# Sums behind the turned maxima, gates awaited later and first casts on VectorE in the 64-wide-head attention, with unrolled linear-attention and gated stages

## The chip, the cores and the metric

The program runs on one core of a Trainium2 chip. TensorE (PE) multiplies and transposes into PSUM, VectorE (DVE) and ScalarE (ACT) work on PSUM and SBUF, GpSimd (POOL) on SBUF alone, and SyncE (SP) issues transfers. The metric is the device time of one execution in microseconds: the median of the runs is compared. A profile is taken of one execution of its own.

## What is computed

`x` holds 32 sequences of 128 tokens of 128 numbers, `cond` one row of 128 per sequence. Four layers follow one another. The change touches the third and the attention of the fourth:

```python
# third layer: linear attention, 16 heads of 8, then a gated projection
xn = layer_norm(x, norm_g, norm_b)
q = softmax((xn @ Wq + bq).reshape(B, T, H, dh), axis=-1)      # over the 8 of a head
k = softmax((xn @ Wk + bk).reshape(B, T, H, dh), axis=1)       # over the tokens
v = (xn @ Wv + bv).reshape(B, T, H, dh)
ctx = jnp.einsum('bnhd,bnhl->bhdl', k, v)
y = jnp.einsum('bnhd,bhdl->bnhl', q, ctx).reshape(B, T, D)
h = layer_norm(y, sn_g, sn_b) * (1.0 + scale) + shift           # scale, shift from cond
x = x + cond[:, None] * (silu(h) @ out_W + out_b)
# fourth layer, attention: 16 heads of 64
x = x + g_msa * attention(modulate(layernorm(x), sh_msa, sc_msa), W_qkv, W_out, b_out)
```

## The kernel before

Tokens stay in SBUF as `tokens` (`m.x`), one sequence per 128x128 tile, tokens on the partitions. Each layer is one or two stages, and a barrier of all engines stands between stages. Inside a stage every engine has its own program, written out by hand; engines wait for one another on semaphores, and each engine works through its program in order. A stage begins with the deviation of each token from statistics that the stage before has left (`deviation`, L255, on ScalarE; `reciprocal_deviation`, L264, on VectorE).

**Linear attention** (`linear_attention`, L988) takes groups of G = 4 sequences, 8 groups. For a group VectorE normalises the four tiles (`norm`, `normed` at L282), TensorE transposes them (L1159), ScalarE applies gain and bias (`affine`, L1024), TensorE projects keys, queries and values (L1165, L1168, L1172). ScalarE adds the keys' bias (L1028); VectorE adds those of queries and values (L1084, L1088), takes the key maxima and negates them (L1094, L1098), takes the query maxima and subtracts them (L1100, L1103). ScalarE takes the exponentials (L1035, four with sums; L1041). TensorE turns both (L1179, L1184), ScalarE copies them out (L1046, L1049), TensorE forms the contexts (L1192), VectorE scales these with the reciprocal key sums and masks them by head (L1119, one product for each sequence), TensorE forms the results (L1199), VectorE divides them by the query sums into `linear` (L1126) and takes their statistics (`token_stats`, L286). VectorE's step is: queries and values of the next group, sums of this one, the norm of the group after next, maxima of the next, result of this one. Two groups stand in front of a loop (`Fori`) whose body holds two, and two behind it. `ht`, `k_exp`, `q_exp`, `qt`, `ctx` have one buffer each.

**Gated output** (`gated_output`, L1218) starts with a transfer of `cond` to all partitions (L1240). VectorE, before its first normalisation, and GpSimd wait for it. GpSimd multiplies the rows by the output bias (L1249) and adds them to the tokens (L1252). Per group VectorE normalises `linear` (L282), TensorE transposes (L1317), ScalarE takes the silu (L1267), TensorE projects (L1324), VectorE multiplies by the condition (L1290), adds to the tokens (L1295) and takes statistics. It too is a loop with groups in front and behind.

**64-wide heads** (`attention64`, L1342) takes 16 groups of two sequences. SyncE loads the gates, 4 MB, first (L1396). VectorE waits for them ahead of its first instruction:

```python
            reciprocal_deviation(nc, dve, m, s, False)
            dve.wait_ge(s.gates_in, 16)
```

TensorE transposes the normalised tiles (L1585) and projects 8 tiles of queries and keys (L1594) and 4 of values (L1603) into two PSUM banks in turn; ScalarE copies each out (L1446) and then casts queries and keys to bf16 (`high`, L1455). From these come the scores (L1614), whose maxima VectorE takes (L1502). TensorE turns the maxima (`turn_tops`, L1623), VectorE casts them to bf16 (`top_by_head`, L1508), and the scores by key are formed with the maxima taken off (`scores_by_key`, L1634, L1638). ScalarE takes their exponentials, four banks a sequence (L1462). TensorE sums them (`sums`, L1664), VectorE inverts the sums (L1524), SyncE spreads these over partitions (L1409), TensorE weighs the values (`weighted`, L1651), VectorE divides (L1514), TensorE projects out (L1672), and VectorE multiplies by the gate and adds (`residual`, L1528, L1533). In TensorE's step for sequence n the sums of n-1 stand behind the first half of the scores by key of n; the turned maxima of n+1 end the step.

## Time and profile before

| | |
|---|---|
| median of 3 runs (lowest to highest) | 1468.15 us (1467.37 to 1473.26) |
| profiled execution | 1464.03 us, its span 1462.0 us |
| busy in the span | PE 79%, PEld 56%, DVE 56%, ACT 42%, POOL 17% |
| mean granted TensorE clock | 0.929 of full speed |
| stages (us from the span's start) | linear attention from about 681, gated output from about 780, 64-wide attention from about 837 |

The span runs from the first to the last instruction of the profiled execution. PE is TensorE's multiplication, PEld its loading of weights. In a time line, the bracket behind a row tells how long the engine stood idle ahead of it and what it waited for.

### The profile page before, as it was taken

Reading aid. Unit: us, or ns where it says so; the run is one execution under the profiler, and the core shown is the slowest. Engines: PE = TensorE matmul, PEld = TensorE weight load, DVE = VectorE, ACT = ScalarE, POOL = GpSimd, SP = SyncE. Lnnn points to the kernel's source line nnn. Section 1 sums busy time; section 2 is a strip of 40 time slices with the busy share of each in tenths; the row PEclk is TensorE's granted clock in tenths of the full one; section 3 lists DMA queues with packets and bytes.
Section 4 is the critical chain, followed back from the end, with each engine's and each line's share of the span. In section 5 each row is a group of like instructions: output and inputs, shape, how many; then the busy total and the mean of one; then the engine's idle time right before and its main releaser. Section 6 shows DMA issues by size and latency. Waiting matters only on the chain. (4 is left out here: it accounts for less than half of the span.)

```text
span 1462.0 us, 35183 instructions
## 1 busy us (share of the span) xinstructions
PE 1161.9 (79%) x13802; PEld 818.8 (56%) x13802; DVE 815.1 (56%) x1686; ACT 617.5 (42%) x1010; POOL 248.7 (17%) x257
## 2 busy tenths in 40 slices
PE   1499998697589886997653448999999999998588
PEld 1256666464366664555552335666666666665456
DVE  5378888333377776354786714555555555555332
ACT  1244444444355443432442235454444554543153
POOL 4435351111334220010004100000000000000031
PEclk9899999898699998999996668999999999999789
DMA  6443532000544440000001020111111111111101
GB/s 244 92 104 81 115 85 57 2 1 10 132 98 103 101 89 2 1 1 0 1 0 58 26 90 15 45 29 36 36 29 40 32 31 41 29 36 37 29 15 43
DMA packets 38350, 73.69 MB, mean 50 GB/s; under 512 B 8096, under 2 KB 24928, under 8 KB 34656
## 3 DMA queue, kind: packets, MB, share of 16 engines
q1 hardware_dynamic: 38240, 72.13, 19.9%
q8 instruction: 80, 1.31, 0.4%
q14 instruction: 30, 0.25, 0.1%
HBM read 40.59 MB, written 14.73 MB: 38 GB/s over the span
## 5 line engine op out<-in xcount | busy, mean ns | idle before, releaser
L535 DVE TENSOR_REDUCE top<-att_s_ps 128x8 f32<-128x1024 f32 x128 | 156.2, 1220 | 73.2 <-PE att_s_ps L672 73.2
L1524 DVE RECIPROCAL att_recip<-att_sum_ps 128x512 f32<-128x512 f32 x32 | 107.4, 3357 | 62.5 <-PE att_sum_ps L1664 62.5
L1594 PE MATMUL att_m_ps<-att_ht,w 128*128 128x256 f32 x512 | 126.0, 401 | 1.1 <-ACT att_ht L1439 1.1
L457 ACT ACTIVATE att_probs<-att_t_ps,all_masked_cols 128x1024 f32<-128x1024 f32 x64 | 71.3, 1114 | 116.2 <-PE att_t_ps L699 116.2
L455 ACT ACTIVATE att_probs<-att_t_ps,all_masked_cols 128x1024 f32<-128x1024 f32 x64 | 71.3, 1114 | 106.9 <-PE att_t_ps L699 106.9
L1634 PE MATMUL att_t_ps<-att_qk 64*128 64x128 f32 x1024 | 97.8, 309 | 14.9 <-DVE att_top_t L1508 14.9
L1462 ACT ACTIVATE att_probs<-att_t_ps 128x512 f32<-128x512 f32 x128 | 71.4, 599 | 88.9 <-PE att_t_ps L1638 88.9
L1594 PEld LDWEIGHTS att_m_ps<-att_ht,w 128*128 128x128 f32 x512 | 93.0, 196 | 25.3 <-ACT att_qk L1446 6.6
L1446 ACT COPY att_qk<-att_m_ps 128x512 f32<-128x512 f32 x128 | 75.1, 586 | 75.5 <-PE att_m_ps L1594 75.5
L1634 PEld LDWEIGHTS att_t_ps<-att_qk 64*128 64x128 f32 x1024 | 81.3, 191 | 38.8 <-issue 26.8
L1502 DVE TENSOR_REDUCE att_top<-att_s_ps 128x4 f32<-128x512 f32 x128 | 80.1, 668 | 29.4 <-PE att_s_ps L1614 29.4
L963 PE MATMUL mlp_out_ps<-w,mlp_hidden 128*128 128x128 f32 x768 | 89.2, 275 | 0.0
L963 PEld LDWEIGHTS mlp_out_ps<-w,mlp_hidden 128*128 128x128 f32 x768 | 87.6, 192 | 1.4 <-issue 1.4
L711 PE MATMUL att_o_ps<-att_probs,v_pad 128*32 128x128 f32 x2048 | 69.2, 275 | 20.6 <-issue 20.6
L1422 POOL TENSOR_TENSOR tokens<-tokens,att_gated_bias 128x256 f32 (+1 forms) x16 | 11.6, 726 | 431.1 <-DVE att_xn L282 431.1
L1651 PE MATMUL att_num_ps<-att_probs,att_v 128*64 128x128 f32 x1024 | 71.8, 283 | 15.7 <-DVE att_ot L1514 10.9
L718 PE MATMUL att_o_ps<-att_probs,ones 128*32 128x128 f32 x2048 | 81.6, 278 | 0.0
L1514 DVE TENSOR_TENSOR att_ot<-att_num_ps,att_spread 128x512 f32<-128x512 f32 x64 | 44.0, 688 | 66.4 <-DMA att_spread<-att_recip 54.2
L1446 ACT COPY att_v<-att_m_ps 128x512 f32<-128x512 f32 x64 | 37.7, 592 | 98.2 <-PE att_m_ps L1603 98.2
L711 PEld LDWEIGHTS att_o_ps<-att_probs,v_pad 128*32 128x32 f32 x2048 | 52.9, 109 | 41.0 <-issue 25.4
L694 PE MATMUL att_t_ps<-q_stack,k_stack 64*128 64x128 bf16 x1024 | 73.1, 220 | 0.8 <-DVE att_top_t L541 0.8
L1651 PEld LDWEIGHTS att_num_ps<-att_probs,att_v 128*64 128x64 f32 x1024 | 56.1, 139 | 29.3 <-issue 21.6
(235 smaller groups left out, 2306.6 us busy)
## 6 DMA issues: line engine op xcount, KB each, us to landing
att_spread<-att_recip SPq DMA_DIRECT2D x256, 64.0 KB, 2.0
q_scratch<-att_q_parts SPq DMA_DIRECT2D x16, 384.0 KB, 2.7
q_stack<-q_scratch SPq DMA_DIRECT2D x32, 192.0 KB
k_scratch<-att_k_parts SPq DMA_DIRECT2D x16, 384.0 KB, 6.0
k_stack<-k_scratch SPq DMA_DIRECT2D x32, 192.0 KB
q_stack<-q_scratch SPq DMA_DIRECT2D x32, 128.0 KB
k_stack<-k_scratch SPq DMA_DIRECT2D x32, 128.0 KB
gates_l<-gate_scratch SPq DMA_DIRECT2D x1, 4096.0 KB, 12.3
```

The source lines that it names most:

```text
L535: nc.vector.tensor_reduce(top[n % 2][:].rearrange("p (r k) -> p r k", r=2)[:, :, QUAD * half:QUAD * (half + 1)], s_ps[:].rearrange("p (r h ...
L694: nc.tensor.matmul(t_ps[:, BANK * r + T * t:BANK * r + T * (t + 1)], k_stack[p][rows, j, T * b:T * (b + 1)], q_stack[p][rows, j, T * b:T * ...
L711: nc.tensor.matmul(o_ps[32 * c:32 * c + 32, 0:T], v_pad[n // G % 3][:, n % G, h, :], probs[n % 2][:, T * h:T * (h + 1)], start=t == 0, sto ...
L718: last = nc.tensor.matmul(o_ps[32 * c:32 * c + 32, T:2 * T], m.ones8[:, t, :], probs[n % 2][:, T * h:T * (h + 1)], start=t == 0, stop=t == ...
L963: last = nc.tensor.matmul(out_ps[p][:, D * b:D * (b + 1)], hidden[p][:, j, T * b:T * (b + 1)], w[:, w2_at + D * j:w2_at + D * (j + 1)], st ...
L1446: nc.scalar.copy(tile_dst(p, i), m_ps[i % 2][:]).then_inc(free[i % 2], 1)
L1462: nc.scalar.activation(probs[b][:, BANK * c:BANK * (c + 1)], t_ps[c % 2][:], ACT.Exp, scale=SCALE64).then_inc(t_free[c % 2], 1)
L1502: nc.vector.tensor_reduce(top[b][:, DH3 * (c % 2) + QUAD * (c // 2):][:, 0:QUAD], s_ps[c % 2][:].rearrange("p (h k) -> p h k", k=T), AX.X, ...
L1524: nc.vector.reciprocal(recip[:], sum_ps[:]).then_inc(s.recip, 1)
L1594: last = nc.tensor.matmul(m_ps[i % 2][:, C * k:C * (k + 1)], m.w3[:, at:at + 128], ht[:], start=True, stop=True)
L1634: nc.tensor.matmul(t_ps[slot][:, T * t:T * (t + 1)], qk[p][r, 1, j, at], qk[p][r, 0, j, at], start=True, stop=False)
L1651: last = nc.tensor.matmul(num_ps[rows[r], T * t:T * (t + 1)], v[p][:, b, DH3 * h:DH3 * (h + 1)], bank[:, T * t:T * (t + 1)], start=True, s ...
```

## The change

Linear attention: GpSimd normalises the tokens and subtracts the query maxima. Most tiles get a second buffer. The reciprocal key sums no longer scale the contexts but the turned queries, on ScalarE, one activation for each sequence in place of one copy for four; VectorE masks the contexts in one product. The result of a group stands one step later. Aggregated statistics go straight to their place. All steps are written out, without a loop. SyncE loads `cond` here, into a tile that both stages hold. Gated output: ScalarE normalises, with scale and shift per token; two buffers for the transposed tiles; no loop. 64-wide heads: VectorE waits for the gates in each `residual`; VectorE makes the first group's casts tile by tile; the first scores stand ahead of the value projections; the sums of n stand at the end of its step, behind the turned maxima of n+1.

```diff
 def linear_attention(nc, m, io):
+        ht, q, kt, v, k_exp, q_exp, qt, ctx_sb = (pair(n, G * T) for n in ("ht", "q", "kt", "v", "k_exp", "q_exp", "qt", "ctx"))
...
+        @block.sync
+        def _(sp):
+            sp.dma_start(m.cond_rows[:].rearrange("p b d -> p (b d)"),
+                         io.cond.rearrange("b d -> (b d)").partition_broadcast(128)).then_inc(s.cond_in, 16)
+            sp.wait_ge(s.cond_in, 16)
...
+            def turned_queries(g):
+                act.wait_ge(s.qt_mm, g + 1)
+                act.wait_ge(s.k_rec, g + 1)
...
+                for b in range(G):
+                    last = nc.scalar.activation(qt[g % 2][:, T * b:T * (b + 1)], qt_ps[:, T * b:T * (b + 1)], ACT.Identity,
+                                                scale=k_rec[g % 2][:, b:b + 1])
...
+            affine(0)
+            keys(0)
+            key_exps(0)
+            affine(1)
+            query_exps(0)
+            for g in range(NG):                 # ScalarE
+                if g + 1 < NG:
+                    keys(g + 1)
+                turned_keys(g)
+                if g + 1 < NG:
+                    key_exps(g + 1)
+                turned_queries(g)
+                if g + 2 < NG:
+                    affine(g + 2)
+                if g + 1 < NG:
+                    query_exps(g + 1)
...
-                for b in range(G):
-                    last = nc.vector.scalar_tensor_tensor(ctx_sb[:, D * b:D * (b + 1)], ctx_ps[:, D * b:D * (b + 1)],
-                                                          k_rec[:, b:b + 1], m.same_head[:].rearrange("p h d -> p (h d)"),
-                                                          ALU.mult, ALU.mult)
+                nc.vector.tensor_tensor(ctx_sb[g % 2][:].rearrange("p (b d) -> p b d", d=D), ...
...
+            key_tops(0)
+            queries(0)
+            values(0)
+            for g in range(NG):                 # VectorE
+                key_sums(g)
+                query_sums(g)
+                if g + 1 < NG:
+                    key_tops(g + 1)
+                    queries(g + 1)
+                context(g)
+                if g + 1 < NG:
+                    values(g + 1)
+                if g > 1:
+                    stats(g - 2)
+                if g > 0:
+                    result(g - 1)
+            stats(NG - 2)
+            result(NG - 1)
+            stats(NG - 1)
+
+        @block.gpsimd
...
+                for b in range(G):
+                    k = G * g + b
+                    last = nc.gpsimd.tensor_scalar(xn[:, b, :], m.x[:, k, :], m.stats[:, k:k + 1, 0], m.rstd[:, k:k + 1],
+                                                   ALU.subtract, ALU.mult)
...
+                nc.gpsimd.tensor_tensor(by_head(q_less[:]), by_head(q[g % 2][:]), to_head(q_top[:]),
+                                        ALU.subtract).then_inc(s.q_less, 1)
...
+            norm(0)
+            norm(1)
+            subtract_tops(0)
+            norm(2)
+            for g in range(1, NG):
+                subtract_tops(g)
+                if g + 2 < NG:
+                    norm(g + 2)
...
+            transposed(0)
+            project_keys(0)
+            project_queries(0)
+            transposed(1)
+            project_values(0)
+            for g in range(NG):                 # TensorE
+                if g + 1 < NG:
+                    project_keys(g + 1)
+                turn_keys(g)
+                if g + 1 < NG:
+                    project_queries(g + 1)
+                turn_queries(g)
+                context(g)
+                if g + 1 < NG:
+                    project_values(g + 1)
+                if g > 0:
+                    result(g - 1)
+                if g + 2 < NG:
+                    transposed(g + 2)
+            result(NG - 1)

 def gated_output(nc, m, io):
-            dve.wait_ge(s.cond_in, 16)
-            def norm(u):
...
+            nc.vector.scalar_tensor_tensor(shift[:], m.stats[:, :, 0], -1.0, m.rstd[:], ALU.mult,
+                                           ALU.mult).then_inc(s.shift, 1)
...
+            def norm(g):                        # ScalarE
...
+                    last = nc.scalar.activation(yn[g % 2][:, b, :], m.linear[:, k, :], ACT.Identity,
+                                                scale=m.rstd[:, k:k + 1], bias=shift[:, k:k + 1])
...
+            norm(0)
+            norm(1)
+            for g in range(NG):
+                silu(g)
+                if g + 2 < NG:
+                    norm(g + 2)

 def attention64(nc, m, io):
             evacuate(0, 0, 0, NJ + 2 * G3)
-            high(0, 0)
             step(0, 0, True)
...
             reciprocal_deviation(nc, dve, m, s, False)
-            dve.wait_ge(s.gates_in, 16)
...
             def residual(g):
+                dve.wait_ge(s.gates_in, 16)
...
+            def first_high():
+                for i in range(NJ):
+                    dve.wait_ge(free[i % 2], 2 + i // 2)
+                    side, j = i // (NJ // 2), 2 * (i % (NJ // 2))
+                    cast = nc.vector.tensor_copy(qk_high[0][:, side, j:j + 2, :], qk[0][:, side, j:j + 2, :])
...
             norm(0)
+            first_high()
...
                     scores_by_key(n, b, p, 0)
                     if more and b == 0:
                         transposed(g + 1)
-                    if before:
-                        sums(n - 1, 1 - b)
...
                     if before:
-                        weighted(n - 1, 1 - b, p_before, 1, follows)
-                    else:
+                        weighted(n - 1, 1 - b, p_before, 1)
+                    if follows:
                         turn_tops(n + 1, 1 - b)
+                    sums(n, b)
 
             transposed(0)
             project_qk(0, range(NJ))
-            for tiles in v_tiles:
-                project_v(0, tiles)
-            for half in range(2):
-                scores(0, 0, 0, 0, half)
+            scores(0, 0, 0, 0, 0)
+            project_v(0, v_tiles[0])
+            scores(0, 0, 0, 0, 1)
+            project_v(0, v_tiles[1])
             turn_tops(0, 0)
```

## Rows read from the trace of the kernel before

**Rows 1.** Busy time by stage: start:end, length, each engine (instructions), clock, DMA share, GB/s.

```profile
680.00:780.50 100.50, 56.82 (x368) 47.35 (x368) 70.33 (x225) 39.84 (x107) 0.00 (x0) 0.91 0.00 1
780.50:837.50 57.00, 20.26 (x96) 17.73 (x96) 42.25 (x121) 14.94 (x35) 20.78 (x16) 0.62 0.09 37
1000.00:1100.00 100.00, 96.21 (x920) 68.02 (x919) 54.96 (x78) 50.48 (x80) 5.33 (x8) 1.00 0.15 33
```

**Rows 2.** VectorE's time line, linear stage: start, length, engine, line, operation, idle before.

```profile
683.69 0.35 DVE L274 RECIPROCAL rstd<-dev 128x32 f32<-128x32 f32 x1 [2.49 <-ACT dev L261]
...
708.75 0.69 DVE L1126 TENSOR_TENSOR linear<-lin_y_ps,lin_q_rec 128x512 f32<-128x512 f32 x1 [1.25 <-PE lin_y_ps L1199]
...
777.50 0.69 DVE L1126 TENSOR_TENSOR linear<-lin_y_ps,lin_q_rec 128x512 f32<-128x512 f32 x1 [1.25 <-PE lin_y_ps L1199]
```

**Rows 3.** Busy time from the first result of the linear stage to the eighth.

```profile
708.75:777.50 68.75, 42.61 (x296) 36.48 (x294) 54.73 (x175) 28.06 (x79) 0.00 (x0) 0.95 0.00 1
```

**Rows 4.** Groups by line, VectorE, linear stage: busy us, mean ns, idle before.

```profile
L1119 DVE SCALAR_TENSOR_TENSOR lin_ctx<-lin_ctx_ps,lin_k_rec,same_head 128x128 f32<-128x128 f32 x32 | 8.9, 340 | 0.0
L282 DVE TENSOR_SCALAR lin_xn<-tokens,stats,rstd 128x128 f32<-128x128 f32 (+1 forms) x32 | 8.3, 323 | 0.0
...
L1112 DVE RECIPROCAL lin_q_rec<-lin_q_sum 128x64 f32<-128x64 f32 x8 | 4.4, 553 | 0.0
```

**Rows 5.** Groups by line, GpSimd, the whole span.

```profile
L1418 POOL TENSOR_TENSOR att_gated_bias<-gates_l,rows 128x256 f32<-128x256 f32 x16 | 11.7, 729 | 14.7 <-DMA gates_l<-gate_scratch 11.9 <-POOL tokens L1422 2.8
L1249 POOL TENSOR_TENSOR gated_gated_bias<-gated_cond,rows 128x512 f32<-128x512 f32 x8 | 10.3, 1294 | 130.3 <-DMA gated_cond<-in_cond 129.0 <-POOL tokens L1252 1.3
...
L398 POOL CAST att_q_parts<-att_rest 128x512 bf16<-128x512 f32 x16 | 10.2, 636 | 1.0
```

**Rows 6.** Time line, gated stage, VectorE and ScalarE.

```profile
787.62 4.12 DVE L282 TENSOR_SCALAR gated_yn<-linear,stats,rstd 128x128 f32<-128x128 f32 x4 [4.81 <-DMA gated_cond<-in_cond]
...
800.35 0.68 DVE L1290 TENSOR_TENSOR gated_gated<-gated_out_ps,gated_cond 128x512 f32<-128x512 f32 x1
801.07 1.27 DVE L1295 TENSOR_TENSOR tokens<-tokens,gated_gated 128x512 f32<-128x512 f32 x1
801.38 1.51 ACT L1267 ACTIVATE gated_zt<-gated_y_ps,mod_b,mod_a 128x128 f32<-128x128 f32 x4 [2.50 <-PE gated_y_ps L1317]
802.44 0.88 DVE L290 BATCH_NORM_STATS2 gated_bn<-tokens 128x6 f32<-128x128 f32 x4
...
836.92 0.17 DVE L297 COPY stats<-gated_bn 128x8 f32<-128x8 f32 x1
```

**Rows 7.** Groups by line, ScalarE: the normalisation of the first attention.

```profile
L427 ACT ACTIVATE att_xn<-tokens,att_shift,rstd 128x128 f32<-128x128 f32 x32 | 15.2, 483 | 0.6 <-DVE att_shift L484 0.6
```

**Rows 8.** Time line, start of the 64-wide stage.

```profile
850.35 1.03 DVE L282 TENSOR_SCALAR att_xn<-tokens,stats,rstd 128x128 f32<-128x128 f32 x2 [10.46 <-DMA gates_l<-gate_scratch]
...
862.44 0.59 ACT L1446 COPY att_qk<-att_m_ps 128x512 f32<-128x512 f32 x1 [0.28 <-PE att_m_ps L1594]
...
870.28 0.40 PE L1614 MATMUL att_s_ps<-att_qk_high 64*128 64x128 bf16 x8 [4.27 <-ACT att_qk_high L1455]
...
879.30 6.32 PE L1594 MATMUL att_m_ps<-att_ht,w 128*128 128x256 f32 x16 [0.26 <-ACT att_ht L1439]
...
885.88 3.80 PE L1594 MATMUL att_m_ps<-att_ht,w 128*128 128x256 f32 x16
```

**Rows 9.** VectorE's casts of 512 columns in SBUF: shortest, median, longest ns.

```profile
L514 DVE CAST att_k_parts<-att_rest x2: 427/843/1259, 50.0 to 362.6; 128x512 bf16<-128x512 f32 x2
```

**Rows 10.** Waits, 840 to 1340: us in total, times, longest.

```profile
PE att_t_ps L1634 <- DVE att_top_t L1508: 14.5, 31, 0.6
```

**Rows 11.** Time line, one turn of the maxima in the steady part.

```profile
1073.84 1.09 ACT L1462 ACTIVATE att_probs<-att_t_ps 128x512 f32<-128x512 f32 x2 [0.88 <-PE att_t_ps L1638]
1074.76 0.33 PE L1623 MATMUL att_t_ps<-ident,att_top 128*128 128x128 f32 x1
...
1076.95 1.07 PE L1664 MATMUL att_sum_ps<-att_probs,ones 128*32 128x512 f32 x8
```

More of the change, by code:

```diff
@@ L1128, in result, with stats @@
+            def stats(g):
                 dve.wait_ge(s.y, g + 1)
-                token_stats(nc, dve, bn, s.bn, s.stats, m.linear, m.stats, g, G)
-            def step(g, p, more, beyond):
-                if more:
-                    evacuate(g + 1, 1 - p)
-                sums(g)
-                if beyond:
-                    norm(g + 2)
-                if more:
-                    maxima(g + 1, 1 - p)
-                result(g)
-            norm(0)
-            evacuate(0, 0)
-            norm(1)
@@ L1144, in _ @@
-            maxima(0, 0)
-            for p in range(2):
-                step(p, p, True, True)
-            with dve.Fori(1, NG // 2 - 1) as i:
-                for p in range(2):
-                    step(2 * i + p, p, True, True)
-            step(NG - 2, 0, True, False)
-            step(NG - 1, 1, False, False)
+                for b in range(G):
+                    nc.vector.bn_stats(bn[:, b, :], m.linear[:, G * g + b, :]).then_inc(s.bn, 1)
+                dve.wait_ge(s.bn, G * (g + 1))
@@ L1296, in residual @@
[L1296 to L1309 removed]
+                nc.vector.tensor_tensor(group(m.x, g), group(m.x, g), gated[g % 2][:], ALU.add).then_inc(s.x, 1)
```

379 lines of the change are left out of this document (186 added, 193 removed).

## The prediction

> **What bounds the kernel now.** I read first the busy time by stage [rows 1]. In the linear-attention stage (680 to 780.5) no engine is full: VectorE works 70.3 of 100.5 us, TensorE 56.8, GpSimd nothing. In the gated stage VectorE works 42.3 of 57. In the 64-wide-head stage's steady part TensorE is busy 96.2% at the full clock, so there only its few waits can be won. Then the time line of each stage: where it starts, what its first instruction waits for, when it ends. From reciprocal deviation to its last statistics the linear stage takes 95.9 us (684.04 to 779.92: the eighth result ends at 778.19 and 1.73 of statistics follow), and its eight results lie 68.75 us apart from first to last [rows 2]: 9.82 a group. VectorE is busy 54.7 of that stretch, 7.8 a group, at a mean granted clock of 0.95 [rows 3]. The gated stage runs from 782.81, where VectorE begins a 4.81 us wait for the condition rows, to 837.09 [rows 6]: 54.3 us. The 64-wide stage opens with a wait of 10.46 us for the gates, from 839.89, and its first scores wait 4.27 us for ScalarE's casts [rows 8].
>
> The sum is made against the profiled execution, 1464.03 us (span 1462.0 and 2.0 around it); that is 4.1 below the median, 1468.15.
>
> **Linear stage.** VectorE loses, per group, four normalisations (8.3 us over 8 groups, 1.04 a group), the subtraction of the query maxima (0.69, a form like the result's [rows 2]), the copy of the statistics (0.17 like the same copy in the gated stage [rows 6]) and, since k_rec now scales the turned queries on ScalarE, four context products of 0.34 for one of 0.69: by busy time 1.11 for 0.69 [rows 4]. That is 2.3 us of 7.8, so 5.5 of work as a floor; adding up what remains at full duration (seven operations of 0.69 like the result, the reciprocal 0.55, two small ones of 0.17, statistics 0.88 and their aggregation 0.38) gives 7.0, less a little where two follow each other without a wait. Its own read-after-write waits stand between most of them, so I take 6.9. ScalarE gets about 0.9 more (four scaled copies like the silu's 1.51 for one of 0.59) and TensorE stays at 42.6 over seven groups, 6.1: both under 6.9. The unrolling and the second buffers let group g+1's projections, maxima and exponentials run beside group g's products; the result comes one step later. So the step is bound by VectorE, provided that GpSimd keeps up.
>
> GpSimd's new work has no row of its own kind. Bounds from its rows: two-tensor operations take 1.29 us at 512 columns and 0.73 at 256, so 0.45 at 128 on that line; a cast, one tensor, takes 0.64 at 512, so at least 0.16 at 128 [rows 5]. A normalisation is one tensor with two scalars a partition: 0.16 to 0.45 by these rows, with no row above; I take 0.46, the dearer end, and 1.3 for the subtraction. That is 3.1 a group, half of 6.9, so its price shows once, at the start (1.9 against 1.1). It would bind from 1.35 us a normalisation on.
>
> When does the first result end? Now 25.4 us after the deviation (709.44 minus 684.04) [rows 2]. The dearer first normalisation adds 0.8; the key maxima no longer stand behind queries, values and the second normalisation, which takes about 3.1 (kt was ready at about 690, the maxima began at 693.2); the first result now stands at the end of the second step, about 2.3 later. Sum nil: 25.4. Then VectorE has five full steps (34.5), a last step without maxima, queries and values (4), and two statistics with a result between them (about 4): end at 68. I add 1 for semaphore waits that VectorE's sum leaves out: 69 against 95.9, **27 us** gained. Bounds: 66 with a cheap normalisation, 80 with one of about 1.6 us.
>
> **Gated stage.** The rows are loaded in the stage before, beside 69 us of work: the 4.81 goes. VectorE's normalisation goes to ScalarE. ScalarE's form has a row, 0.48 with scale and bias a partition [rows 7]; four overlap like the silu's 1.51 [rows 6], so 3.1 us a group with the silu. From 782.81: shift 0.4, two groups' normalisation 3.2, table load 1.3, silu 1.5, first product 1.9 at half clock: VectorE starts at 8.3. Per group it has 0.68, the addition, 0.88, 0.38 and waits of 0.2: 2.8 us, but 3.4 while GpSimd works, since the addition then takes 1.27 [rows 6]. GpSimd needs 2.9 a group, 23 us: four groups at 3.4, four at 2.8, end at 33; I take 34 against 54.3: **20 us**. If only ScalarE bound, 31; with every activation at full duration, 38.
>
> A point on that contention. The rows show the addition of two SBUF tensors at 1.27 and normalisations at about 1.03 each (4.12 for four) while GpSimd works, but the PSUM product at 0.68 and the statistics at 0.88 for four, with GpSimd busy too. The Trainium skill, "GPSIMD Engine Reference", section 8 (Key points), says that GpSimd shares its SBUF interfaces with VectorE and collides with instructions in a two-port mode or with two SBUF inputs. By that rule the linear stage, whose VectorE instructions read PSUM with one SBUF tensor or one SBUF tensor alone, is not slowed, save the tiny negation; the trace agrees for the two kinds just named. Maxima from SBUF beside GpSimd have no row; that is a rival below.
>
> **64-wide stage, its start.** VectorE normalises at once: 10.46 goes [rows 8]. GpSimd, which needs the gates itself, still waits; the first residual that needs them comes two sequences later, the transfer lands 10.5 after the start, so nothing is late for it. Its first two normalisations took 1.03 beside GpSimd, about 0.6 alone: 0.4. Casts: now the last q/k tile is copied at 863.03 and the first scores start at 870.28, behind four v copies and ScalarE's two casts. VectorE, idle there, casts each tile as it comes, 0.43 to 1.26 us for this form [rows 9] against a tile every 0.87; scores 0.7 after the last copy, 6.6 earlier. So scores start 12.9 after 839.89 instead of 30.4. Then: scores 0.4, two v tiles 1.9, scores, two v tiles 2, turned maxima 0.7 with the cast; scores by key at 18.1. They run from there at the full clock if it holds: now TensorE stood idle from 866 to 870 and its sixteen projections from 879.30 took 6.32, the next sixteen, from 885.88, only 3.80 [rows 8]. In the new order its longest gap there is 1.2 us, so I take the full level: 6.8 from 18.1 to the point that lies at 46.0 now, so 24.9, **21 us** earlier; 17 if the low level stays.
>
> **Sums behind the turned maxima.** In the steady part TensorE waits 31 times, 14.5 us, for the cast of the turned maxima [rows 10]. The sums (1.07) now stand in that hole of 0.4 to 0.6. They need the sequence's last exponential, which ends at 1074.93, while the turned maxima end at 1075.09 [rows 11]; the scores behind them needed it already, so no new dependence, 0.16 of slack. The reciprocal then starts earlier, and the spread transfers and divisions behind it only gain slack. Next late is the wait for the gated product, about 0.3 a pair, which stays: **14.5 us**.
>
> **Sum.** 27 + 20 + 21 + 14.5 = 82.5; 1464.0 - 82.5 = 1381.5 for a profiled run, plus 4.1: 1386.
>
> **The rivals.**
> 1. GpSimd bounds the linear stage: at 2 us a normalisation it needs 9.5 a group, the stage ends near 90, 21 are lost: 1407. For: no row of the kind. Against: four times its two-tensor line. 0.12.
> 2. The sums only move the wait: if the last exponential comes 0.6 us later against the maxima than the 1074.93 row, TensorE waits as long in front of them and 14.5 are lost: 1400. For: 0.16 of slack. 0.10.
> 3. GpSimd and VectorE slow each other in the linear stage as in the addition (1.27 for 0.69, 1.84 times): GpSimd's 3.1 us a step become 5.7, VectorE does 3.1 of its 6.9 in them and loses 2.6 a step, 21 over eight: 1407. For: maxima beside GpSimd have no row. Against: the two rows at 0.68 and 0.88. 0.07. By the skill's rule it does not happen.
> 4. Slower than before: GpSimd again, in one place, but so dear that it eats the other stages' 55 as well. The linear stage would have to last 151; 127 of it for 32 normalisations: from 4.0 us each, nine times my value; at 4.3 it is 1478. 0.03.
> 5. The change doesn't do what it says, the stages start as late as now: to end within 0.5% all but 7 of 82 would have to vanish, which no row suggests: 0.02.
>
> **Numbers.** The forecast 1386 has 0.66, its own range 1374 to 1396. Stage ranges: linear 16 to 30, gated 16 to 23, start 17 to 22, sums 10 to 17; all low 1409, all high 1376. Range 1373 to 1409, which takes in rivals 1 and 2. A measurement here tells about 0.5%, 7 us, from no change. Faster 0.95, same 0.02, slower 0.03.
>
> **What would show it.** Right: results in the linear stage about 7 us apart with VectorE nearly full and the full clock; normalisations on GpSimd under 1 us; no wait for condition rows; first projections of the 64-wide stage some 2 us behind the deviation, its second sixteen at 3.8; no wait of scores by key for the cast, sums in its place. Wrong: GpSimd filling the linear step, VectorE instructions longer there than now, TensorE waiting for the exponentials in front of the sums, or half-clock stretches where now there are none.

## The result, and the profile after

| | before | after |
|---|---|---|
| median of the runs side by side | 1469.24 us (4) | 1385.35 us (4) |
| profiled execution, its span | 1464.03, 1462.0 | 1382.44, 1380.4 |
| linear stage, reciprocal deviation to last statistics | 95.9 | 67.8 |
| gated stage, the same | 54.3 | 32.1 |
| 64-wide stage, reciprocal deviation to the second sixteen projections | 46.0 | 24.1 |
| from there to the end of the span | 576.1 | 565.5 |

A stretch begins where the stage's reciprocal deviation (`rstd<-dev`) ends. The second sixteen projections are those of the second pair of sequences, `att_m_ps<-att_ht,w` x16 at 814.89 below.

The ratio is 0.942, 95% interval 0.940 to 0.944; the forecast was 1386, the range 1373 to 1409. The four stretches gain 28.1, 22.2, 21.9 and 10.6; what lies between and ahead of them costs 1.2, which makes the 81.6 us of the two spans. In this order the prediction had 27, 20, 21 and 14.5.

Busy time by stage, kernel after, columns as in [rows 1], the engines in the order PE, PEld, DVE, ACT, POOL; the third is 100 us of the 64-wide stage's steady part:

```profile
684.78:752.58 67.80, 51.96 (x368) 44.29 (x368) 52.64 (x145) 42.25 (x129) 33.54 (x40) 0.90 0.06 26
708.48:751.26 42.78, 35.18 (x262) 30.43 (x260) 39.06 (x113) 27.84 (x86) 17.86 (x21) 0.96 0.00 1
...
924.00:1024.00 100.00, 95.63 (x930) 67.85 (x925) 56.70 (x82) 50.04 (x80) 5.81 (x8) 1.00 0.14 32
```

The first line is the whole linear stage, the second runs from its first result to the end of its last. VectorE is busy 39.1 of 42.8 us there, 91%; it was 54.7 of 68.75 [rows 3]. TensorE has the same 368 instructions as in [rows 1]; they now lie beside VectorE's.

VectorE's time line in the linear stage, kernel after (start, length, engine, line, operation, idle before):

```profile
684.43 0.35 DVE L274 RECIPROCAL rstd<-dev 128x32 f32<-128x32 f32 x1 [2.50 <-ACT dev L261]
...
708.48 0.69 DVE L1151 TENSOR_TENSOR linear<-lin_y_ps,lin_q_rec 128x512 f32<-128x512 f32 x1 [0.20 <-PE lin_y_ps L1273]
...
730.14 0.69 DVE L1151 TENSOR_TENSOR linear<-lin_y_ps,lin_q_rec 128x512 f32<-128x512 f32 x1
...
737.02 0.69 DVE L1151 TENSOR_TENSOR linear<-lin_y_ps,lin_q_rec 128x512 f32<-128x512 f32 x1
737.62 0.17 DVE L1131 RECIPROCAL lin_k_rec<-lin_k_sum 128x4 f32<-128x4 f32 x1
737.75 0.69 DVE L1135 TENSOR_REDUCE lin_q_sum<-lin_q_exp 128x64 f32<-128x512 f32 x1
...
752.20 0.38 DVE L1160 BATCH_NORM_AGGREGATE stats<-lin_bn 128x2 f32<-128x6 f32 x4
```

Against [rows 2]: results in the steady part lie 6.88 us apart (730.14, 737.02), not 9.82; from 730.14 until the last result, at 750.57, no row of VectorE shows an idle time in front of it, and the next step follows at once. GpSimd's groups by line in this stage, kernel after:

```profile
L1190 POOL TENSOR_SCALAR lin_xn<-tokens,stats,rstd 128x128 f32<-128x128 f32 x32 | 25.0, 793 | 30.2 <-DVE rstd L274 25.5 <-PE lin_x_ps L1218 4.7
L1198 POOL TENSOR_TENSOR lin_q_less<-lin_q,lin_q_top 128x512 f32<-128x512 f32 x8 | 8.6, 1077 | 19.4 <-DVE lin_q_top L1108 19.4
```

A normalisation is 0.79 us, outside the bounds of 0.16 to 0.45 read from [rows 5]; four of them and a subtraction are 4.2 us of a 6.88 us step, so GpSimd's work is hidden behind VectorE's.

The start of the 64-wide stage, kernel after, several engines:

```profile
790.40 0.35 DVE L274 RECIPROCAL rstd<-dev 128x32 f32<-128x32 f32 x1 [2.63 <-ACT dev L261]
790.79 0.60 DVE L282 TENSOR_SCALAR att_xn<-tokens,stats,rstd 128x128 f32<-128x128 f32 x2
...
800.69 0.88 POOL L1494 TENSOR_TENSOR att_gated_bias<-gates_l,rows 128x256 f32<-128x256 f32 x1 [11.59 <-DMA gates_l<-gate_scratch]
...
802.36 0.43 DVE L1642 CAST att_qk_high<-att_qk 128x512 bf16<-128x512 f32 x1 [0.51 <-ACT att_qk L1522]
...
802.85 0.40 PE L1699 MATMUL att_s_ps<-att_qk_high 64*128 64x128 bf16 x8 [1.14 <-DVE att_qk_high L1642]
...
810.86 3.77 PE L1679 MATMUL att_m_ps<-att_ht,w 128*128 128x256 f32 x16 [0.73 <-ACT att_ht L1515]
...
814.89 3.80 PE L1679 MATMUL att_m_ps<-att_ht,w 128*128 128x256 f32 x16
```

Answering [rows 8]: the normalisation starts at once, only GpSimd waits for the gates, the first scores start 12.1 us after the deviation (30.4 before), and the sixteen projections that took 6.32 take 3.77. The granted clock over them is 1.00 (810.86 to 814.63); it was 0.58 (879.3 to 885.6), near the lower of the two levels, 1.2 GHz of 2.4.

TensorE's waits in the 64-wide stage, 791 to 1291, kernel after (us in total, times, longest):

```profile
PE att_m_ps L1679 <- ACT att_ht L1515: 12.8, 16, 0.8
...
PE att_num_ps L1736 <- DVE att_gated L1603: 5.9, 15, 0.6
PE att_num_ps L1736 <- DVE att_ot L1588: 3.7, 2, 1.9
```

The wait of [rows 10], 14.5 us in 31 times, is down to 0.4 us, once. At the head of the list stands one that was small. The same view of the kernel before, 840 to 1340:

```profile
PE att_m_ps L1594 <- ACT att_ht L1439: 1.1, 2, 0.8
```

What it is shows in the time line of one group, kernel after:

```profile
1019.72 0.60 ACT L1538 ACTIVATE att_probs<-att_t_ps 128x512 f32<-128x512 f32 x1 [2.75 <-PE att_t_ps L1723]
...
1019.91 0.40 PE L1699 MATMUL att_s_ps<-att_qk_high 64*128 64x128 bf16 x8
1020.21 0.80 ACT L1515 ACTIVATE att_ht<-att_m_ps,mod_b,mod_a 128x128 f32<-128x128 f32 x2
...
1021.11 1.10 PE L1679 MATMUL att_m_ps<-att_ht,w 128*128 128x256 f32 x4 [0.81 <-ACT att_ht L1515]
```

The query projections need ScalarE's modulated tokens `att_ht`, and ScalarE first has an exponential (1019.72) of the scores by key that TensorE has only just left. Before the change the 1.07 us of sums stood between the transposition of the tokens, on which `att_ht` waits, and the projections, once per pair of sequences.

### The profile page after: what moved, and what is told of

The parts are those of the page before. It is cut to its first block and busy times, and to the rows that moved or that the text cites. A ratio compares the mean times of both kernels' runs of the same rounds, so it can differ in the third digit from the quotient of the medians.

```text
span 1380.4 us, 34890 instructions
## 1 busy us (share of the span) xinstructions
PE 1144.5 (83%) x13802; PEld 805.5 (58%) x13802; DVE 784.5 (57%) x1583; ACT 627.7 (45%) x1064; POOL 283.0 (21%) x297
## 5 line engine op out<-in xcount | busy, mean ns | idle before, releaser
L1679 PE MATMUL att_m_ps<-att_ht,w 128*128 128x256 f32 x512 | 122.4, 393 | 12.8 <-ACT att_ht L1515 12.8
L1522 ACT COPY att_qk<-att_m_ps 128x512 f32<-128x512 f32 x128 | 74.9, 585 | 69.9 <-PE att_m_ps L1679 69.9
L1719 PEld LDWEIGHTS att_t_ps<-att_qk 64*128 64x128 f32 x1024 | 77.8, 187 | 44.9 <-issue 28.3
L1498 POOL TENSOR_TENSOR tokens<-tokens,att_gated_bias 128x256 f32 (+1 forms) x16 | 11.7, 730 | 406.1 <-DVE att_xn L282 406.0
L1736 PE MATMUL att_num_ps<-att_probs,att_v 128*64 128x128 f32 x1024 | 70.9, 281 | 16.4 <-DVE att_ot L1588 10.5
L718 PE MATMUL att_o_ps<-att_probs,ones 128*32 128x128 f32 x2048 | 81.6, 278 | 0.0
L711 PEld LDWEIGHTS att_o_ps<-att_probs,v_pad 128*32 128x32 f32 x2048 | 52.9, 109 | 41.2 <-issue 25.4
L699 PE MATMUL att_t_ps<-att_top_t,pair_row 64*128 64x128 bf16 x1024 | 72.9, 220 | 0.0
```

The lines of the kernel that those rows point to most:

```text
L699: mm = nc.tensor.matmul(t_ps[:, BANK * r + T * t:BANK * r + T * (t + 1)], m.pair_row[rows, j, :], top_t[n % 2][rows, :], start=False, stop ...
L711: nc.tensor.matmul(o_ps[32 * c:32 * c + 32, 0:T], v_pad[n // G % 3][:, n % G, h, :], probs[n % 2][:, T * h:T * (h + 1)], start=t == 0, sto ...
L718: last = nc.tensor.matmul(o_ps[32 * c:32 * c + 32, T:2 * T], m.ones8[:, t, :], probs[n % 2][:, T * h:T * (h + 1)], start=t == 0, stop=t == ...
L1522: nc.scalar.copy(tile_dst(p, i), m_ps[i % 2][:]).then_inc(free[i % 2], 1)
L1679: last = nc.tensor.matmul(m_ps[i % 2][:, C * k:C * (k + 1)], m.w3[:, at:at + 128], ht[:], start=True, stop=True)
L1719: nc.tensor.matmul(t_ps[slot][:, T * t:T * (t + 1)], qk[p][r, 1, j, at], qk[p][r, 0, j, at], start=True, stop=False)
```

## The experiments

The theory after reading the two traces: the sums filled one hole and opened another, once a pair of sequences, and what they gain lies mostly elsewhere. Its rivals are in the expectations. A run's whole time also carries the first 684 to 690 us, which are the same code in every kernel, so the stages are compared from one milestone to the next in the profiles, and the medians stand beside. A gated product is VectorE's product with the gates (`att_gated`), once a pair of sequences; the time from one to the next is called a pair.

**b_sums: the sums alone.**

```diff
                     scores_by_key(n, b, p, 0)
...
-                    if before:
-                        sums(n - 1, 1 - b)
...
                     scores_by_key(n, b, p, 1)
                     if before:
-                        weighted(n - 1, 1 - b, p_before, 1, follows)
-                    else:
+                        weighted(n - 1, 1 - b, p_before, 1)
+                    if follows:
                         turn_tops(n + 1, 1 - b)
+                    sums(n, b)
```

> The kernel before with one edit: the sums of weights stand directly behind the turned maxima of the same step. The prediction's term was 14.5 us for this, so it expects a ratio of 0.990 (1469 to 1455). The reading of the two traces expects less: the wait for att_top_t (14.5) goes, a wait for att_ht of 0.8 us in 15 or 16 groups (12.8) comes, so 0.17 us per pair of sequences (30.73 to 30.56 between two gated results, 13 pairs, 2 us), some 1.4 at the first pair and 6.6 in the last two pairs, where the sums come earlier: 9 to 11 us, ratio 0.993. A rival has the 10.6 us that the changed kernel gains behind its second projections come from the edits at the stage's start (the clock, the first pairs), not from the sums: then this run gains 2 to 4 us, ratio 0.998, and b_start gains over 28.

Measured: 1458.43 beside 1470.45, ratio 0.992 (0.990 to 0.993). By milestones of the profile, from the stage's reciprocal deviation on:

| stretch | before | b_sums | after |
|---|---|---|---|
| deviation to first gated product | 90.65 | 88.74 | 67.35 |
| 13 pairs, first to fourteenth gated product | 399.48 | 396.32 | 397.24 |
| last two pairs | 53.80 | 48.32 | 47.18 |
| sixteenth gated product to the end | 78.18 | 78.13 | 77.88 |

The sums alone gain 10.6 us in the stage (12.0 by the medians): 1.9 at the first pairs, 3.2 in thirteen, 5.5 in the last two. TensorE's waits, 849 to 1349, of this kernel:

```profile
PE att_m_ps L1594 <- ACT att_ht L1439: 12.4, 16, 0.8
```

So the new wait belongs to the move of the sums and to nothing else in the change. The gain at the end has its own reason. There no next pair is projected, TensorE is not full, and the end of the stage hangs on the chain sums, reciprocal, spread transfer, division. VectorE's time line, kernel before, from the fourteenth gated product:

```profile
1330.02 0.42 DVE L1528 TENSOR_TENSOR att_gated<-att_num_ps,gates_l 128x256 f32<-128x256 f32 x1 [1.60 <-PE att_num_ps L1672]
...
1339.26 3.36 DVE L1524 RECIPROCAL att_recip<-att_sum_ps 128x512 f32<-128x512 f32 x1 [2.01 <-PE att_sum_ps L1664]
...
1354.93 3.36 DVE L1524 RECIPROCAL att_recip<-att_sum_ps 128x512 f32<-128x512 f32 x1 [4.21 <-PE att_sum_ps L1664]
```

and of b_sums:

```profile
1334.15 0.42 DVE L1528 TENSOR_TENSOR att_gated<-att_num_ps,gates_l 128x256 f32<-128x256 f32 x1 [2.60 <-PE att_num_ps L1670]
...
1341.46 3.36 DVE L1524 RECIPROCAL att_recip<-att_sum_ps 128x512 f32<-128x512 f32 x1
...
1353.92 3.36 DVE L1524 RECIPROCAL att_recip<-att_sum_ps 128x512 f32<-128x512 f32 x1 [0.46 <-PE att_sum_ps L1662]
```

The two reciprocals start 9.24 and 24.91 us after the gated product before, 7.31 and 19.77 with the sums moved. VectorE waited 4.21 for the sums and now waits 0.46.

**b_start: the start of the 64-wide stage alone.** The gates are awaited in `residual`, `first_high` casts on VectorE, and the first scores stand between the value projections, as in the change's diff; the sums and the other stages are those of before.

> The kernel before with only the start of the 64-wide-head stage changed: gates awaited by the residual, first casts on VectorE, first scores between the projections. The prediction's term is 21 us: ratio 0.9857 (1469 to 1448), and the second projections end 24 to 25 us after the reciprocal deviation instead of 46.0. The rival named with b_sums expects 30 us here, ratio 0.980. If part of the gain depends on the shorter stages ahead (the granted clock), it is under 18.

Measured: 1452.86 beside 1470.45, ratio 0.988 (0.986 to 0.990). The first gated product comes 70.59 us after the deviation instead of 90.65, 20.1 earlier, and the thirteen pairs take 400.5. The rival of 30 us falls. The median gains 17.6, just under the 18 below which the expectation saw a dependence on the stages ahead; but the start itself has its 20.1, and some 3 us are given back behind it: against the kernel before the thirteen pairs take 1.0 longer in this profile, the last two 1.0 (54.8) and the rest 1.0 (79.1). The 1.0 of the thirteen pairs belongs to the edit. `residual` now has a second wait, each time it runs: VectorE's gated product starts 0.21 to 0.25 us behind the last matmul that it needs in b_start, in the changed kernel and in all kernels made from it that keep this wait, and 0.14 to 0.18 in those without it (before, b_sums, b_stages). TensorE, which waits for this product, loses these 0.07 in each pair: 30.8 for 30.73 here. The other two differences are no larger than what the same code shows from profile to profile (in those of the changed kernel and of the kernels made from it with the same loop the last two pairs take 47.2 to 48.8 and the rest 77.8 to 81.5).

**b_stages: the linear and the gated stage alone**, with `attention64` of before.

> The kernel before with only the unrolled linear-attention and gated stages of the changed one (with the condition rows loaded in the linear stage); the 64-wide-head stage is that of before. Sum of the two terms of the prediction: 27 + 20 = 47 us; the traces of the two kernels show 28.1 + 22.2 = 50.3 less the gaps between stages: 49 us, ratio 0.967 (1469 to 1420). If the three parts add up, the gains of b_sums, b_start and this run together are the 84 us of the whole change within 4 us; if they interact (clock at the stage's start), the sum is off by more.

Measured: 1413.61 beside 1470.45, ratio 0.9615 (0.960 to 0.963). From the linear stage's reciprocal deviation to that of the 64-wide stage it takes 105.27 us, against 155.85: 50.6. The three parts gain 12.0, 17.6 and 56.8 by their medians, 86.4 together; the whole change gains 83.9 beside its own runs of before. They add up within the 4 us named. That the medians give 56.8 where the profiles give 50.6 lies in the kernel before, whose profiled execution, at 1464.03, is 6.4 us below its median here. Part of that is the linear stage: from deviation to deviation it takes 98.8 us in this profile, 102.7 in b_start's and 101.5 in b_sums's, with VectorE busy 69.4 to 69.5 us in all three, TensorE 56.8, 61.2 and 59.9 for the same 368 instructions, and a mean granted clock of 0.90, 0.83 and 0.85. The new one takes 69.9 to 70.9 in eight profiles. So the linear stage gains 28 us against the profile on which the prediction was made, and some 31 to 32 against the other two.

**a_fill: work put into the new hole.** In the changed kernel, first step of each pair:

```diff
                         scores(*scores_next, 0)
+                    if b == 0 and before:
+                        weighted(n - 1, 1 - b, p_before, 0)
                     if more and b == 0:
                         project_qk(g + 1, q_tiles)
...
-                    if before:
+                    if b == 1:
                         weighted(n - 1, 1 - b, p_before, 0)
```

> The changed kernel with one move on TensorE: in the first step of each pair of sequences the first half of the weighted values of the previous sequence (1.09 us) stands ahead of the query projections instead of behind them. The reading that the sums used to cover the wait for att_ht (0.8 us in 15 or 16 groups) expects that wait to vanish and no other in its place, 0.87 us per pair less (30.56 to 29.7), 12 us in all: 1385 to 1373, ratio to the kernel before 0.9345. A rival expects another wait in its place (for att_ot, since the divided result of the previous sequence ends only 1.0 us before the weighted values now start, or for the maxima): then 0 to 4 us, 1382 to 1385, ratio 0.941 to 0.943, and the new wait shows on TensorE with 0.5 us or more in 15 groups.

Measured: 1374.85, ratio 0.935 (0.933 to 0.936). The pair takes 29.69 to 29.72 instead of 30.54 to 30.57, 0.85 less. TensorE's waits, 793 to 1280:

```profile
PE att_num_ps L1736 <- DVE att_gated L1603: 5.9, 15, 0.6
PE att_s_ps L1699 <- DVE att_top L1576: 3.5, 2, 2.0
PE att_num_ps L1736 <- DVE att_ot L1588: 2.6, 1, 2.6
PE att_m_ps L1679 <- ACT att_ht L1515: 1.5, 2, 0.8
```

The wait for `att_ht` falls from 16 times to 2, those at the stage's start, and none takes its place in the loop. The last two pairs give some 2 back (49.5).

**a_fill2: the next wait in the list.** On top of a_fill, second step:

```diff
+                    if more and b == 1:
+                        project_v(g + 1, v_tiles[1])
                     if b == 1 and not first:
                         pe.wait_ge(s.gated, g)
...
-                    if more and b == 1:
-                        project_v(g + 1, v_tiles[1])
                     scores_by_key(n, b, p, 1)
```

> As a_fill, and in the second step of each pair the second pair of value projections (1.98 us) stands ahead of the wait for the gated product instead of behind the weighted values. a_fill showed a pair of 29.70 us with 0.37 of it a wait for att_gated. If that wait is covered and nothing else comes late: 29.3 a pair, 5 us under a_fill (1374.9), 1370, ratio 0.9315. If VectorE is late with what stands behind the divided result (maxima, statistics, the cast of the turned maxima, all of which move back by 1.9 us), a wait for att_top_t of 0.3 us or more comes in its place: 1373 to 1377, ratio 0.934 to 0.936.

Measured: 1368.58, ratio 0.930 (0.928 to 0.931), the fastest here. The pair takes 29.23 to 29.28, and what is left of that wait, 791 to 1272, is

```profile
PE att_num_ps L1736 <- DVE att_gated L1603: 0.6, 1, 0.6
```

No wait for `att_top_t` came in the loop, though VectorE's division moved back by 1.5 us (3.19 behind the gated product at 1004.44, 1.71 in a_fill).

**a_gates: the gates awaited early again**, `dve.wait_ge(s.gates_in, 16)` back behind `reciprocal_deviation`.

> The changed kernel with the wait for the gates back ahead of the first normalisation of the 64-wide-head stage. The prediction put 10.46 us of its 21 for the stage's start to this wait alone: the stage's first gated product comes 10 to 11 us later than in the changed kernel (67.35 us after the reciprocal deviation there), 1396, ratio 0.949. A rival: the idle time costs the granted clock too, as before the change, where the first sixteen projections took 6.32 us instead of 3.80: then 13 to 15 us, 1399, ratio 0.951.

Measured: 1398.07, ratio 0.950 (0.948 to 0.952). The first gated product comes 78.04 us after the deviation, 10.7 later than in the changed kernel and 9.9 later than in a_again, its second profile. The start, VectorE and TensorE:

```profile
801.98 1.04 DVE L282 TENSOR_SCALAR att_xn<-tokens,stats,rstd 128x128 f32<-128x128 f32 x2 [10.13 <-DMA gates_l<-gate_scratch]
...
822.61 3.77 PE L1680 MATMUL att_m_ps<-att_ht,w 128*128 128x256 f32 x16 [0.72 <-ACT att_ht L1515]
```

The wait costs itself and no clock: the sixteen projections keep their 3.77 at a granted clock of 1.00, and the 32 ahead of them take 8.90 at 0.83, beside 8.77 at 0.84 in the changed kernel. So the rival falls by the rows, though the median alone lies as near to its 0.951 as to 0.949. In the profiles another 3.0 us lie at the end of the run: from the sixteenth gated product on this one takes 80.9 at a mean granted clock of 0.91, the changed kernel's 77.9 at 0.95.

**a_again, a_casts: the casts and the order of the first scores.** a_again is the changed kernel once more. a_casts puts `high(0, 0)` back on ScalarE behind its copies and the first scores back behind all projections.

> The changed kernel once more, unedited, as the measure for the two runs beside it and for how far its stages differ between executions: 1385, ratio 0.942. From the nine profiles so far: linear plus gated stage 105 to 106 us from reciprocal deviation to reciprocal deviation, first gated product of the 64-wide-head stage 67 to 68 us after its own, the pair of sequences 30.55 to 30.57, the last two pairs together 47 to 49.

> The changed kernel with the first casts of the 64-wide-head stage back on ScalarE behind all its copies and the first scores back behind all projections; the gates stay awaited late. The prediction's 21 us were 10.46 for the gates' wait and about 10.5 for this part (6.6 earlier scores, some 4 from the clock that the idle TensorE lost). a_gates has shown 10.7 for the wait. So here the first gated product comes 9 to 11 us later than in a_again: 1395, ratio 0.949. If the granted clock stays at its higher level in spite of the gap of some 4 us in front of the first scores, only the 6.6 are lost: 1391, ratio 0.946.

Measured: a_again 1384.46, ratio 0.941 (0.940 to 0.943); a_casts 1394.46, ratio 0.948 (0.947 to 0.950). The first gated product comes 78.36 us after the deviation, 68.12 in a_again: 10.2. TensorE in a_casts, whose deviation ends at 789.62:

```profile
809.15 0.40 PE L1690 MATMUL att_s_ps<-att_qk_high 64*128 64x128 bf16 x8 [4.27 <-ACT att_qk_high L1531]
...
818.19 6.32 PE L1670 MATMUL att_m_ps<-att_ht,w 128*128 128x256 f32 x16 [0.27 <-ACT att_ht L1515]
```

Against a_again, whose first scores start 12.9 us after the deviation (12.1 in the changed kernel's first profile), they start 6.7 later, at 19.5. From there to the sixteen projections it is 1.0 more, and these take 6.32 again, 2.5 more than 3.77. The granted clock is 1.00 from 801.3 up to the first scores, the gap included, 0.54 from there to the projections and 0.58 over them. So the clock at this place hangs on the gap of 4.27 in front of the first scores, not on the longer wait for the gates.

**a_linnorm: the linear stage's normalisations back on VectorE**, one group of four behind `values(g + 1)`.

> The changed kernel with the normalisations of the linear-attention stage on VectorE instead of GpSimd (the subtraction stays on GpSimd). The prediction took the stage as bound by VectorE at 6.9 us a step with GpSimd's work hidden, though its normalisation took 0.78 us and not the 0.46 assumed. Four normalisations on VectorE are 1.04 us of busy time a group in the kernel before: if VectorE bounds the step, it becomes 7.9 to 8.2 us and the stage 7 to 10 us longer: 1393 to 1395, ratio 0.948. If something else bounds the step (the chain from result to result over the engines, or GpSimd), the step stays near 6.9 and the stage gains 1 us at its start: 1384, ratio 0.941.

Measured: 1396.92, ratio 0.949 (0.947 to 0.951); from deviation to deviation 78.6 us against 70.9 and, in a_again, 70.2: 7.7 to 8.4 longer. By groups the normalisations take 8.9 us of VectorE:

```profile
L282 DVE TENSOR_SCALAR lin_xn<-tokens,stats,rstd 128x128 f32<-128x128 f32 x32 | 8.9, 342 | 1.2 <-PE lin_x_ps L1214 1.2
...
L1120 DVE TENSOR_REDUCE lin_k_top<-lin_kt 128x4 f32<-128x512 f32 x8 | 5.5, 686 | 4.1 <-ACT lin_kt L1041 3.6
L1108 DVE TENSOR_REDUCE lin_q_top<-lin_q 128x64 f32<-128x512 f32 x8 | 5.5, 686 | 0.3
```

Where the granted clock is 1.00 results lie 8.01 us apart (720.68 to 728.69, 738.36 to 746.37), 1.1 more than 6.88, and four normalisations in a row take 1.11: there VectorE bounds the step. Two later steps take 9.67 and 8.65 at 0.82 and 0.80, and VectorE waits for TensorE in them, so some of the longer stage is clock. The median is 3 to 4 us higher than the stage explains. In the profile the end of the run took that much longer: from the sixteenth gated product on 81.5 at a mean granted clock of 0.90, the changed kernel's 77.9 at 0.95, with TensorE busy 66.0 and 62.8 for the same 352 instructions.

**a_twice: GpSimd with twice the normalisations.** Each is done a second time into a tile that nothing reads.

> The changed kernel with every normalisation of the linear-attention stage done twice on GpSimd, the second one, into a tile that nothing reads, behind the four that count. The prediction said that GpSimd binds from 1.35 us a normalisation on; twice 0.78 is 1.56, so GpSimd needs 4 x 1.56 + 1.08 = 7.3 us a step against VectorE's 6.87. If that is right the results lie 7.3 to 7.5 apart, with VectorE idle before the query sums or the key maxima, and the stage is 5 to 8 us longer (3 of them at its start): 1391, ratio 0.946. A rival, that something beside VectorE and GpSimd already leaves no slack (a wait chain over the engines), expects more than 10; that the extra work hides altogether, ratio 0.942.

Measured: 1389.53, ratio 0.944 (0.943 to 0.946); the stage is 4.2 us longer than in a_again (74.41 against 70.23). GpSimd's time line:

```profile
720.94 3.12 POOL L1191 TENSOR_SCALAR lin_xn<-tokens,stats,rstd 128x128 f32<-128x128 f32 x4
724.04 3.12 POOL L1198 TENSOR_SCALAR lin_again<-tokens,stats,rstd 128x128 f32<-128x128 f32 x4
727.12 1.07 POOL L1205 TENSOR_TENSOR lin_q_less<-lin_q,lin_q_top 128x512 f32<-128x512 f32 x1
728.18 3.12 POOL L1191 TENSOR_SCALAR lin_xn<-tokens,stats,rstd 128x128 f32<-128x128 f32 x4
```

GpSimd has no idle time left and its step is 7.24 us (720.94, 728.18), while VectorE now waits some 0.6 for the query exponentials in each. At 0.79 us a normalisation VectorE bounds the step, at 1.56 GpSimd does; the 1.35 of the prediction lies between. The stage lost 1 us less than the least that was expected.

**a_cond: the condition rows loaded in the gated stage**, GpSimd and VectorE waiting for them there.

> The changed kernel with the load of the condition rows back in the gated stage (GpSimd waits for it before its first product, VectorE before its first). The prediction put 4.81 us to this load. The trace of the changed kernel shows VectorE's first product 9.6 us after the stage's first instruction and the load lands some 7 us after its issue, so the early load would be worth nothing there by itself; but GpSimd starts 7 us later and is busy beside VectorE for two groups more, whose additions take 0.95 instead of 0.7: 1 us. So 1385 to 1387, ratio 0.942 to 0.943, against 1390, ratio 0.945, by the prediction's term.

Measured: 1387.61, ratio 0.944 (0.942 to 0.946), which by itself can't be told from either value. The stage decides: 35.14 us from deviation to deviation, 35.02 in a_again. GpSimd and VectorE:

```profile
761.11 1.26 POOL L1329 TENSOR_TENSOR gated_gated_bias<-cond_rows,rows 128x512 f32<-128x512 f32 x1 [17.86 <-DMA cond_rows<-in_cond]
...
764.40 0.69 DVE L1372 TENSOR_TENSOR gated_gated<-gated_out_ps,cond_rows 128x512 f32<-128x512 f32 x1 [8.28 <-PE gated_out_ps L1407]
```

The rows land 5.2 us after the deviation, VectorE's first product comes 3.3 later and waits for TensorE. In the new stage the load is hidden either way: what the 4.81 us of [rows 6] cost was that the normalisation stood behind the wait.

## Why the prediction was right or wrong, step by step

**Linear stage: the mechanism was right, two sizes in it were not.** 27 was 28.1. VectorE bounds the step (a_linnorm, a_twice) at 6.88 for 6.9, and the first result ends 24.4 us after the deviation (25.4 taken). Mis-sized was GpSimd's normalisation, 0.79 where 0.46 was taken and 0.45 was called the upper row: the line through two-tensor operations of 256 and 512 columns doesn't carry over to a form with two scalars a partition. The reserve that the step named, binding from 1.35 (by its own numbers, 6.9 less 1.3 for four, it is 1.40), is what saved it; the subtraction was 1.08 for 1.3. At the stage's start the dearer normalisations cost 1.3 us more than taken (3.13 for 1.84), and that this does not show is luck: the first result was to stand 2.3 us further behind the first key maxima, and it stands as far behind them as before (692.96 to 708.48, 15.5; 693.18 to 708.75, 15.6). Rival 1 did not come. Nor did rival 3: VectorE's maxima take 0.69 beside GpSimd, 0.69 in a_linnorm, where GpSimd has only the subtraction, and 0.67 to 0.68 in the kernel before, where it has nothing.

**Gated stage: the mechanism was right, 22.2 for 20.** The term too dear, by 1.5 us in four groups, was the addition beside GpSimd; another 1 was a margin on the sum. One group, kernel after, and the addition of a later group, when GpSimd has no more work:

```profile
770.52 1.27 POOL L1328 TENSOR_TENSOR gated_gated_bias<-cond_rows,rows 128x512 f32<-128x512 f32 x1
770.67 0.69 DVE L1371 TENSOR_TENSOR gated_gated<-gated_out_ps,cond_rows 128x512 f32<-128x512 f32 x1
771.39 0.94 DVE L1377 TENSOR_TENSOR tokens<-tokens,gated_gated 128x512 f32<-128x512 f32 x1
771.87 1.60 POOL L1330 TENSOR_TENSOR tokens<-tokens,gated_gated_bias 128x512 f32<-128x512 f32 x1
...
777.44 0.69 DVE L1377 TENSOR_TENSOR tokens<-tokens,gated_gated 128x512 f32<-128x512 f32 x1
```

In the first group the addition takes 0.94, not the 1.27 of [rows 6], so a group takes 3.03 and not 3.4. Here it starts 0.40 us ahead of the end of GpSimd's instruction (771.79) and ends 0.54 behind it (772.33). In the kernel before it started at 801.07, with GpSimd's addition still running:

```profile
800.51 1.27 POOL L1252 TENSOR_TENSOR tokens<-tokens,gated_gated_bias 128x512 f32 x1 [0.17 <-POOL gated_gated_bias L1249]
```

That one ends at 801.78, the addition 0.56 later, at 802.34. All six additions of the two kernels that begin inside a GpSimd instruction, with 0.39 to 0.74 us of it left, end 0.54 to 0.56 behind it; the ten others take 0.69. So the price was no rate: it is set by how much of the other engine's instruction is left. The Trainium skill, "SBUF — State Buffer", section "Who interferes with whom", says that a VectorE instruction with two SBUF inputs contends with a GpSimd instruction that reads SBUF, and that the port pair which the two share is locked by one of them at a time. The trace agrees: 0.54 to 0.56 behind the end, and GpSimd's own next addition, which meets VectorE's, takes 1.60 for 1.27.

**Start of the 64-wide stage: the mechanism was right.** 21 was 21.9. Undone by themselves the gates are worth 9.9 to 10.7 (10.46 taken) and casts and order with the clock 10.2 to 11.0 (some 10.5 taken), by the two profiles of the changed kernel. The clock kept its upper level, as taken. What was put at nothing is the wait that each `residual` now has: 1.0 us in thirteen pairs (b_start).

**Sums: the step that failed.** 14.5 was 10.6, in b_sums over the whole stage and in the whole change behind the second sixteen projections, and the route was another. The prediction asked what else could be late in the place to which the sums move, and named the exponentials (rival 2; TensorE waits 0.2 us for them, once) and the gated product. It did not ask what the sums covered in the place that they leave: ScalarE's modulation, for which TensorE now waits 0.8 us once a pair, 12.8 in all where it was 1.1. So 14.1 us of waits went and 11.7 came. In thirteen pairs the move therefore brought 3.2 (b_sums; 2.2 are left in the whole change, which has the 1.0 of the gates' wait against it) where twice 0.4 to 0.6 a pair was counted. That this is the cause is shown from both sides: the wait comes with the move alone (b_sums), and it goes, with 0.85 us a pair, when other work is put in its place (a_fill). That rival 2's 14.5 were not lost too is due to the other miss: "only gain slack" was said of the reciprocal behind the sums, which holds in the full loop but not in the last two pairs, where the earlier reciprocal brought 5.5 (b_sums) to 6.6 (the change).

**The sum** came within 1 us because these errors met: 1.1, 2.2 and 0.9 too little on three terms, 3.9 too much on the fourth, and 1.2 lost ahead of and between the stages. So near a hit is luck. One term of four was wrong, by a quarter and in its mechanism.

## What to carry to other kernels

When an instruction is moved into a hole, read both places: what fills the new one, and whose latency it was covering in the old one; then put other ready work into that, as a_fill and a_fill2 did for 16 to 17 us. Count a move's gain separately for the full loop and for its first and last rounds: in the full loop the earlier reciprocals were worth nothing, in the last two rounds they were 5 to 7 us. An engine with idle time may be given an operation whose price no row shows, if the price at which it would bind is worked out and lies far off. A wait that is long fulfilled is not free (0.07 us here) where another engine waits for the instruction behind it.

## What the hardware showed that was not expected

- GpSimd takes 0.79 us for a 128x128 f32 subtract-and-multiply with two scalars a partition, 3.12 to 3.13 for four, the same while VectorE idles (684.89, at the stage's start) and while it is full. That is longer than its own two-tensor operation on 128x256 (0.73), and VectorE does it in 0.32 to 0.34.
- GpSimd's subtraction takes 1.08 on 512 columns when each number of its second operand serves eight neighbouring columns, against 1.27 for an addition of two full operands and 1.27 for a product whose second operand, 128 columns, serves four sequences.
- A further wait on a semaphore that is long fulfilled puts VectorE's gated product 0.07 us later behind the matmul that releases it (0.21 to 0.25 for 0.14 to 0.18).
- Two waits of TensorE of different length had different effects on its clock: behind 19.4 us without work at the stage's start (a_gates) the projections ran as in the changed kernel, 3.77 at a granted clock of 1.00. Behind the 4.27 us in front of the first scores (a_casts) the scores ran at 0.54 and the sixteen projections took 6.32 at 0.58, and in b_stages, behind a gap of the same length, the scores ran at 0.54 too and the projections took 4.73 at 0.80. Why the clock rose earlier there was not tried.
- The last stretch of the run, from the sixteenth gated product on, is the same code everywhere and takes 77.7 to 81.5 us, at mean granted clocks of 0.95 to 0.90. Differences of 3 us between two medians can come from there.
